# Decoder stack on one core: negated row maxima with the scale in the query tables, and two later starts for GpSimd work

### What is the reference?

```python
# C: routing
logits = jnp.einsum('gth,he->gte', xg, w_router)
probs = jax.nn.softmax(logits, axis=-1)
...
dispatch = jax.nn.one_hot(priority, EXPERT_CAPACITY, dtype=xg.dtype)
combine = probs[..., None] * dispatch
...
# D: causal attention, 16 heads of 64
q = apply_rope(pos, q)
k = apply_rope(pos, k)
q = q * SCALE                      # SCALE = 64 ** -0.5 = 1/8
sim = jnp.einsum('bhid,bhjd->bhij', q, k)
sim = jnp.where(causal_mask, neg, sim)
attn = jax.nn.softmax(sim, axis=-1)
out = jnp.einsum('bhij,bhjd->bhid', attn, v)
...
x = _layernorm(x + _L1_attn_ref(x, ...), axis=-1)    # this norm gives x4
x = _layernorm(x + _L1_xattn_ref(ctx_1024, x, L1_xattn_Wq), axis=-1)
```

### What was edited?

Three things are done. In stage D the factor 1/8 moves from the exponential into a second pair of rotary tables used for the queries, so two more tables of 128x256 are loaded; the two maxima reductions write their negated result straight into `D_nb`, and the instruction that scaled them by -1/8, with the wait between, is gone. In stage C GpSimd waits for all four comparisons before its first gate product. At the end of stage D GpSimd waits for both rows of x4 before it starts the masked copies for pair p + 2.

```diff
+    c["cos_q"], c["sin_q"] = c["cos"] * DH ** -0.5, c["sin"] * DH ** -0.5
...
+        cos_q, sin_q = sb("cos_q_sb", [128, SEQ]), sb("sin_q_sb", [128, SEQ])
+        cos_k, sin_k = sb("cos_sb", [128, SEQ]), sb("sin_sb", [128, SEQ])
+        cos_of, sin_of = (cos_q, cos_k), (sin_q, sin_k)
...
         def stage_C_gpsimd(pool, p):
             pool.wait_ge(*C_p_ok(p, 1))
+            pool.wait_ge(*C_D_ok(p, TILES))
             for t in range(TILES):
-                pool.wait_ge(*C_D_ok(p, t + 1))
                 pool.tensor_tensor(C_cb[:, t], C_D[:, t], C_p[:, t, :].unsqueeze(2).to_broadcast([128, EXPERTS, CAP]),
                                    ALU.mult).then_inc(C_cb_ok.sem, 1)
...
                         ins = act.activation(D_p[:, u % 2, hh, keys], ps[:, 2 + 2 * (u % 2) + hh, keys], ACT.Exp,
-                                             bias=D_nb[:, u % 2, t, hh:hh + 1], scale=DH ** -0.5,
+                                             bias=D_nb[:, u % 2, t, hh:hh + 1],
                                              accum_out=D_sum[:, u % 2, t, hh:hh + 1])
...
             def maxima(u):
                 dve.wait_ge(*D_s_ps(p, u + 1))
+                dve.wait_ge(*D_exp(p, max(u - 1, 0)))
                 s = ps[:, 2 + 2 * (u % 2):4 + 2 * (u % 2), :]
-                dve.tensor_reduce(D_mx[:, u % 2, 0, :], s[:, :, 0:128], AX.X, ALU.max)
-                link(dve.tensor_reduce(D_mx[:, u % 2, 1, :], s[:, :, 128:KEYS], AX.X, ALU.max))
-                dve.wait_ge(*D_exp(p, max(u - 1, 0)))
-                dve.tensor_scalar(D_nb[:, u % 2].rearrange("p t h -> p (t h)"), D_mx[:, u % 2].rearrange("p t h -> p (t h)"),
-                                  -DH ** -0.5, None, ALU.mult).then_inc(D_nb_ok.sem, 1)
+                dve.tensor_reduce(D_nb[:, u % 2, 0, :], s[:, :, 0:128], AX.X, ALU.max, negate=True)
+                dve.tensor_reduce(D_nb[:, u % 2, 1, :], s[:, :, 128:KEYS], AX.X, ALU.max, negate=True)\
+                   .then_inc(D_nb_ok.sem, 1)
...
                 power(3)
                 if head:
+                    pool.wait_ge(*x4_ok(p, ROWS))
                     start_A_gpsimd(pool, p + 2)
...
-VCHAIN = 115
+VCHAIN = 99
```

More of the change, by code:

```diff
@@ L193, in decoder @@
         D_wv, D_wo = sb("D_wv_sb", [128, INNER]), sb("D_wo_sb", [128, HP, DIM])
-        cos, sin = sb("cos_sb", [128, SEQ]), sb("sin_sb", [128, SEQ])
+        cos_q, sin_q = sb("cos_q_sb", [128, SEQ]), sb("sin_q_sb", [128, SEQ])
+        cos_k, sin_k = sb("cos_sb", [128, SEQ]), sb("sin_sb", [128, SEQ])
+        cos_of, sin_of = (cos_q, cos_k), (sin_q, sin_k)
         causalb = sb("causalb", [128, 128], bf16)
         loads_D = [(D_gamma, a["D_gamma"]), (D_beta, a["D_beta"]), (D_w, a["D_w"]), (D_wv, a["D_wv"]),
-                   (D_wo, a["D_wo"]), (cos, a["cos"]), (sin, a["sin"])]
+                   (D_wo, a["D_wo"]), (cos_q, a["cos_q"]), (sin_q, a["sin_q"]), (cos_k, a["cos"]), (sin_k, a["sin"])]
         E_w = sb("E_w_sb", [128, 128])
@@ L278, in decoder @@
         D_qk = even([128, 2, 2, TOK])
-        D_mx, D_nb = sb("D_mx", [128, 2, 2, 2]), sb("D_nb", [128, 2, 2, 2])
+        D_nb = sb("D_nb", [128, 2, 2, 2])
         D_sum, D_rs = sb("D_sum", [128, 2, 2, 2]), sb("D_rs", [128, 2, 2, 2])
@@ L1189, in rope_parts @@
                 bank = proj_bank(n)
+                cos, sin = cos_of[kind], sin_of[kind]
                 dve.wait_ge(*D_sw_ok(p, n + 1))
@@ L1239, in stage_D_gpsimd @@
                                    D_sw[second, kind, :].rearrange("p (r t) -> p r t", r=ROWS),
-                                   sin[second, :].unsqueeze(1).to_broadcast([64, ROWS, SEQ]), ALU.mult)\
+                                   sin_of[kind][second, :].unsqueeze(1).to_broadcast([64, ROWS, SEQ]), ALU.mult)\
                     .then_inc(D_sin_ok.sem, 1)
```

### What did one profiled run look like?

One profiled execution on the slowest core, in us unless ns is written; L12 is line 12 of the kernel. 1 busy time (PEld: TensorE's weight loads), 2 busy tenths in 40 slices (PEclk: granted clock), 3 DMA queues, 4 the chain that ended last, 5 costly groups with the idle time before them and its releaser, 6 DMA issues. The chain is left out here.

```text
span 1104.4 us, 15841 instructions
## 1 busy us (share of the span) xinstructions
PE 895.5 (81%) x5600; PEld 676.7 (61%) x5600; DVE 616.8 (56%) x1485; ACT 468.8 (42%) x1133; POOL 266.6 (24%) x231
## 2 busy tenths in 40 slices
PE   5986998789867997789867998879886658788865
PEld 3865876546655875746655886736673436556653
DVE  3547554479647464459746574358923233369724
ACT  2422322377625222268634421366743203367632
POOL 3003012255231002155421001144501011244301
PEclk8967986899989896989998995989996858889988
DMA  8100000000000000000000000000000000000000
GB/s 302 63 1 10 1 1 10 10 1 1 1 1 2 12 1 10 11 1 1 2 1 1 10 1 10 1 1 1 1 1 0 10 0 1 0 1 1 1 1 10
DMA packets 11136, 13.73 MB, mean 12 GB/s; under 512 B 1318, under 2 KB 9900, under 8 KB 10668
## 3 DMA queue, kind: packets, MB, share of 16 engines
q1 hardware_dynamic: 11052, 12.66, 3.3%
HBM read 11.61 MB, written 1.05 MB: 11 GB/s over the span
## 5 line engine op out<-in xcount | busy, mean ns | idle before, releaser
L1495 POOL TENSOR_TENSOR rstd<-rstd,minus_half 128x2 f32<-128x2 f32 (+1 forms) x48 | 37.8, 789 | 337.8 <-DVE rstd L1658 337.8
L1156 ACT ACTIVATE even<-ps,D_nb 128x128 f32<-128x128 f32 (+1 forms) x256 | 104.1, 422 | 21.4 <-DVE D_nb L1205 21.4
L1245 POOL TENSOR_TENSOR even<-even 128x512 f32<-128x512 f32 x64 | 81.2, 1268 | 106.3 <-issue 97.2
L1194 DVE TENSOR_TENSOR even<-ps,sin_sb 32x512 f32<-32x512 f32 x128 | 87.1, 681 | 31.3 <-ACT D_sw L1140 29.0
L1238 POOL TENSOR_TENSOR even<-D_sw,sin_sb 64x512 f32<-64x512 f32 x64 | 81.2, 1269 | 58.2 <-ACT D_sw L1140 52.8
L1164 ACT ACTIVATE even<-ps 128x768 f32<-128x768 f32 x64 | 51.9, 811 | 78.7 <-PE ps L1064 78.7
L1140 ACT ACTIVATE D_sw<-ps 32x512 f32<-32x512 f32 x128 | 75.5, 590 | 15.2 <-PE ps L1038 13.4
L1064 PE MATMUL ps<-pack_A_sb,even 128*128 128x128 f32 x384 | 56.3, 285 | 28.1 <-ACT even L1156 15.0
L1038 PE MATMUL ps<-even,D_w_sb 128*128 128x512 f32 x128 | 73.4, 658 | 3.5 <-ACT even L1132 3.5
L496 PE MATMUL ps<-odd 96*128 96x33 f32 x512 | 68.8, 292 | 7.9 <-DVE x L571 7.7
L496 PEld LDWEIGHTS ps<-odd 96*128 96x128 f32 x512 | 67.0, 210 | 11.5 <-DVE x L571 5.5
(11 more groups left out here) (257 smaller groups left out, 1926.5 us busy)
## 6 DMA issues: line engine op xcount, KB each, us to landing
C_wi_sb<-in_C_wi SPq DMA_DIRECT2D x1, 2048.0 KB, 7.8
C_wo_sb<-in_C_wo SPq DMA_DIRECT2D x1, 2048.0 KB, 12.2
x<-in_x SPq DMA_DIRECT2D x5, 256.0 KB, 2.8
ctx<-in_ctx SPq DMA_DIRECT2D x4, 256.0 KB, 2.9
D_w_sb<-in_D_w SPq DMA_DIRECT2D x1, 1024.0 KB, 13.9
out<-ysum SPq DMA_DIRECT2D x4, 256.0 KB, 2.3
even<-in_F_w SPq DMA_DIRECT2D x2, 256.0 KB, 3.3
D_wv_sb<-in_D_wv SPq DMA_DIRECT2D x1, 512.0 KB, 14.5
```

The costliest lines, as they stand in the source:

```text
L1156: ins = act.activation(D_p[:, u % 2, hh, keys], ps[:, 2 + 2 * (u % 2) + hh, keys], ACT.Exp, bias=D_nb[:, u % 2, t, hh:hh + 1], scale=DH ** ...
L1194: dve.tensor_tensor(rows(D_t[dst, kind, 1, :]), rows(ps[src, bank, :]), sin[src, :].unsqueeze(1).to_broadcast([32, ROWS, SEQ]), ALU.mult)
L1245: pool.tensor_tensor(D_qk[:, hp % 2, kind, :], D_t[:, kind, 0, :], D_t[:, kind, 1, :], ALU.add)\
```

### How long did it take before?

| | |
|---|---|
| median of 3 runs | 1104.02 us (1102.61 to 1108.49) |
| the profiled execution | 1106.17 us, span 1104.4 us, mean granted clock 0.875 |
| busy share of the span: PE, DVE, ACT, POOL | 81%, 56%, 42%, 24% |
| VectorE's scaling of the maxima (L1205), 64 of 128x4 | 40.58 us in all, 0.17 us at least and 1.277 us at most, median 0.477 |
| ScalarE's exponentials idle until L1205 | 21.4 us, 28 times |
| TensorE's transposes of x4 (L1261) idle until the norm | 21.5 us, 6 times |
| the masked copies of stage A (L527) | 8, each 3.63 us |
| stage C at 686 us: first comparison, the next three | 0.69 us, 3.43 us |
| granted clock in stage D (four stretches) | 0.98, 0.98, 0.95, 0.95 |

### Faster or slower?

Faster: a run takes 2.8% less time than it did.

| | before | after |
|---|---|---|
| median | 1103.78 us (4 runs, 1102.61 to 1108.49) | 1073.98 us (4 runs, 1066.66 to 1077.1) |
| ratio | | 0.9717, 95% interval 0.9687 to 0.9748 |
| profiled execution, span | 1106.17 us, 1104.4 us | 1066.66 us, 1064.8 us |
| mean granted clock of that execution | 0.875 | 0.885 |

The kernel is 2.8% faster, 30 us by the medians. The traced execution of the kernel after is the fastest of its four, 6 us ahead of the next; a second trace of the same kernel, from the experiments, has a span of 1074.7 us at a mean granted clock of 0.871 and stands nearer to the median.

What follows compares the result with a forecast made beforehand. VectorE (4.88 us a unit, scaling held by GpSimd) or TensorE (4.34 us) paces stage D; the x4 norm takes 7.25 us beside GpSimd's copies. Gains of 17, 11 and 2 us make 30: 1074 us, range 1063 to 1087.

Steps and rivals of the forecast that it cites:

- stage D: Stage D: all 40.6 us of scalings go, TensorE's 4.34 us a unit stays as the floor; 17 us gained together.
- Steady units of D: Stage D: units paced by VectorE gain about 0.55 us each; exponentials waited for the scaling 28 times, about 15 us.
- First units of D: Stage D: the first unit of each of four stages gains some 0.5 us more, making 17 us for D.
- Norm of x4: End of D: 6.65 us less in each of two pairs; copies hold a stage E scaling about 1.2 us; 11 us together.
- Stage C: Stage C: comparisons 0.69 us each instead of 3.43 for three, mostly hidden behind matmuls; about 0.5 us four times, 2 us.
- The strongest way to lose: Other small VectorE operations meet GpSimd, delayed copies hold stage E and reach A's scores late: 1110 us; slower given 0.02.

### Why was the prediction right, and which of its terms were not?

The prediction was 1074 us and the measured median is 1073.98 us (ratio 0.9717, 0.9687 to 0.9748). The sizes below are from a second traced execution of the kernel after, whose span of 1074.7 us lies nearer to the median than the 1064.8 us of the first, against a span of 1104.4 us before. The total is hit, but its terms are not: stage D was forecast to give 17 us and gave 24.4, the norm of x4 was forecast at 11 and its stages E gave 8.1, and the 2 us of stage C are not there.

**The main cause.** In stage D a VectorE multiplication of four numbers per partition, SBUF to SBUF, began inside GpSimd's rotary product of 1.27 us and could end only with it, so that it took up to 1.277 us instead of 0.17. VectorE then paced the unit: 4.88 us from one to the next where it was held each time, and 4.57 to 4.80 us in the mean of the eleven later units of a stage. Without it TensorE paces all of these at 4.33 us. With the maxima written negated and nothing else changed the kernel took 0.9876 of the time (0.9831 to 0.992), and its stages D 417.9 us instead of 437.7. That it was the holding and not the length of the chain is shown by the kernel in which a third instruction stands in the same place, a reduction over one element of each of the four: it takes 0.157 us every time, the units stay at 4.33 us, stages D at 416.9 us, and the kernel at 0.9822 (0.9772 to 0.9873).

**Steady units of D: 15 us forecast, 14.4 measured.** The forecast took 28 waits of the exponentials times the difference of the two unit times, 0.55 us. The traces give it directly: the eleven intervals that begin with the fourth to the fourteenth unit add up to 50.2, 50.2, 51.8 and 52.8 us in the four stages before, and to 11 times 4.33 in each after, a difference of 14.4 us. That the product comes so near is in part luck: four of the 28 waits stand in the first units, and the 24 others are 0.27 to 0.52 us long, 10.4 us together.

**First units of D: 2 us forecast, 13.3 measured. This is the step that missed most.** I counted 0.5 us a stage for the direct delay, and nothing for TensorE's clock. The interval from the start of the second unit's scores to that of the third's was 9.62, 9.61, 9.55 and 10.41 us before and is 7.17, 7.16, 7.24 and 7.24 after; the one behind it was 4.36, 4.36, 5.78 and 5.79 and is 4.33. At the start of D nothing else is ready for TensorE while the first exponentials are made, so the time that VectorE is held is idle time of TensorE (3.67 to 3.85 us a stage before, 2.75 to 2.83 after). And there is more to it than the delay, as the timeline of TensorE in the first stage shows. Before:

```profile
233.12 1.09 PE L1064 MATMUL ps<-pack_A_sb,even 128*128 128x128 f32 x6 [3.85 <-ACT even L1156]
234.00 1.91 PE L1038 MATMUL ps<-even,D_w_sb 128*128 128x512 f32 x2
```

After:

```profile
232.25 0.87 PE L1067 MATMUL ps<-pack_A_sb,even 128*128 128x128 f32 x6 [2.75 <-ACT even L1159]
232.97 1.02 PE L1041 MATMUL ps<-even,D_w_sb 128*128 128x512 f32 x2
```

And in the kernel with the changed maxima alone, in its fourth stage D:

```profile
961.86 1.54 PE L1067 MATMUL ps<-pack_A_sb,even 128*128 128x128 f32 x6 [2.83 <-ACT even L1159]
963.19 1.92 PE L1041 MATMUL ps<-even,D_w_sb 128*128 128x512 f32 x2
```

After an idle time of 3.85 us the same two matmuls of a projection take 1.91 us instead of 1.02: TensorE's clock had fallen from 2.4 to 1.2 GHz. Windows over that interval in the kernel before and after give the granted clock as 0.82 and 1.00 (stretch, its us, busy us of PE, PEld, DVE, ACT and POOL, granted clock, share of the DMA engines, GB/s):

```profile
228.02:237.64 9.62, 5.77 (x33) 4.07 (x31) 4.33 (x8) 5.54 (x20) 3.03 (x3) 0.82 0.00 2
```

```profile
228.25:235.42 7.17, 4.38 (x33) 2.94 (x32) 3.11 (x6) 4.43 (x18) 3.00 (x3) 1.00 0.00 1
```

In the three kernels that still have the scaling the clock fell in this place in twelve of twelve stages (0.66 to 0.82 granted over the interval); in both traces of the kernel after in none of eight, and in the three other kernels with the changed maxima in one stage of four each, after idle times of 2.82 to 2.94 us. One such fall with equal instructions cost 9.57 less 7.24 and 5.98 less 4.33, 4.0 us. So the change gives back 0.8 to 1.1 us of idle time a stage and, most times, a fall of the clock as well. The Trainium skill ("TensorE: Matmul & The Clock Gate", "What's actually happening") says that the clock is at 1.2 GHz after idling and at 2.4 GHz after sustained work. The rows here agree: 1.91 us and 1.02 us for the same two matmuls.

**Norm of x4: 11 us forecast, about 8 measured.** GpSimd's masked copies start behind the norm of x4 instead of beside it. The norm's part was right: 7.25 us fell to 0.61 in each of two pairs. What comes back was put at one thing, a scaling of four numbers in stage E that the copies now hold for 1.2 us. It is held for 2.90 us, because it starts 4.5 us after the norm's end where it started 6.2 us after it before, while the copies, begun right behind the norm, need 7.24 us. But the 1.7 us by which the scaling starts sooner are gained as well, so the longer hold costs about nothing against the forecast. What the forecast left out is TensorE's clock, on both sides of the scaling. The windows below are from x4's transposes for the second row to the scaling, and from the transposes of stage E's probabilities to the end of its matmuls with the values; the columns are as above, and the third row is the transposes. Before:

```profile
580.94:587.13 6.19, 6.19 (x30) 4.86 (x31) 1.77 (x4) 1.15 (x3) 0.00 (x0) 0.65 0.00 0
589.11:592.55 3.44, 2.45 (x20) 2.24 (x21) 0.65 (x3) 2.53 (x6) 0.00 (x0) 1.00 0.00 0
589.11 0.88 PE L1284 MATMUL ps<-pack_A_sb,even 128*128 128x128 f32 x6 [1.29 <-ACT even L1309]
```

After:

```profile
559.29:563.76 4.47, 4.42 (x30) 3.52 (x31) 1.77 (x4) 1.15 (x3) 4.36 (x2) 1.00 0.00 0
568.47:573.90 5.43, 4.44 (x19) 4.07 (x20) 1.23 (x5) 3.85 (x9) 0.00 (x0) 0.50 0.00 0
568.47 1.54 PE L1287 MATMUL ps<-pack_A_sb,even 128*128 128x128 f32 x6 [4.03 <-ACT even L1312]
```

TensorE no longer idles 7.14 us for the norm, and its matmuls in front of the scaling run at a granted clock of 1.00 instead of 0.65 (the four that project x4 take 1.34 us instead of 1.91). In exchange it idles 4.03 us instead of 1.29 until the exponentials that wait for the held scaling, and behind that the granted clock is 0.50 instead of 1.00: the six transposes take 1.54 us instead of 0.88. Added up for this stage E: 8.4 us less up to the scaling, 2.7 more from its start to the first exponential, 1.4 more behind that, which leaves the 4.25 us measured, where 5.5 were forecast. With the copies' wait for x4 as the only change the kernel took 0.9946 of the time (0.9921 to 0.9971), its first two stages E 18.9 us instead of 23.2, with the same 4.03 us of idle time and the same 1.54 us. The hold is of the same kind as that which the change removes from stage D.

**Stage C: 2 us forecast, none measured.** GpSimd's gate products were made to wait for all four one-hot comparisons, so that VectorE's comparisons run unheld. With that alone the kernel took 1.0039 of the time (1.0007 to 1.0071). The comparisons ran unheld at 0.69 us, but there was little to gain: TensorE's gathering matmuls, 0.80 us each in the mean, had stood idle for them 1.6 us in all four stages together (1.3 with the wait), and the stages didn't shorten (172.1 us, 171.4 before). Why that kernel is slower by 0.4% is not settled; its fourth stage C and its first stage D ran at a lower granted clock than in the trace before (0.82 against 0.88, 0.92 against 0.95).

**How the terms sum.** In the second trace of the kernel after, steady and first units of D give 14.4 and 13.3 us, the rest of stages D takes back 3.3 (the granted clock behind the last scores was 0.89 to 0.92 in three stages, and 0.98 to 1.00 before), stages E give 8.1, and all else takes back 2.8: 29.7 us of span. The forecast's 17, 11 and 2 gave 30. That the sum agrees so well is luck: a term that was 11 us too small met two that were 5 us too large together and 6 us lost in places that the forecast didn't name.

**The strongest way to lose, 1110 us,** was that other small VectorE operations would be held and the late copies would reach stage A's scores. One operation was newly held, for 2.9 us twice; the reciprocal of the row sums took 178 ns at the median and 180 at most, no instruction waited for the copies, and they ended 10.6 us ahead of stage F.

**What stays open.** The changed maxima and the wait for x4 together took 0.973 of the time (0.9683 to 0.9777), more than the product of the two measured alone, 0.982. The traces show no surplus: against the span before, that kernel's is 24.9 us shorter and those of the two parts 16.9 and 6.6, and its stages D and E show the sum of the two parts and nothing beyond. Two things could account for it. The kernel before was itself at 1110.62 us beside the pair and at 1106.18 beside the parts, and two traces of one and the same kernel differ by 9.9 us in stretches whose granted clock differs. That either does wasn't tested. Why the clock fell after one idle time of 2.83 us in the first unit of D and not after another is open too.

### What carries over to other kernels?

A VectorE operation on a few numbers whose duration varies from 0.17 us to that of a GpSimd operation is held by it; look at the minimum and the maximum of its line, not at its mean, and ask for an operation in that place that isn't held, before shortening the chain. Price such a delay by where it falls: in steady state it is worth only the distance to the next bound (here 0.55 us), at a stage's start it is worth its whole length and perhaps a fall of TensorE's clock. When GpSimd work is moved off one such operation, find the next one that it will cover, at the time it will have when the path is faster, and look at the granted clock behind the idle time that this new hold gives TensorE.

### What did the runs show of the hardware that was not expected?

- In the first unit of stage D an idle time of TensorE of 3.65 to 3.85 us was followed by a lower clock in twelve of twelve stages; after 2.75 to 3.02 us it was in three of twenty (9.57 us at a granted clock of 0.68, in the worst of them, against 7.24 at 1.00). In stage E the six transposes behind an idle time of 4.03 us took 1.54 us in eight of eight, and behind one of 1.16 to 1.30 us they took 0.88 in eight of eight.
- A reduction over an axis of one element negated 128x4 numbers in 157 to 159 ns in all 64 units, where the multiplication in the same place took 170 to 1277 ns. A reciprocal of the same size, SBUF to SBUF, stayed at 167 to 180 ns before and after.
- One and the same kernel had a span of 1064.8 and of 1074.7 us, with every unit of stage D equal within 0.02 us; the difference sits in stretches whose granted clock differs (0.85 against 0.91 in one).
